# A gated cross-attention and channel-mixing block: the opening in another order, and position weights transposed window by window

## The edit

On all engines, step 0 and its special cases are taken out of the loop, which now starts at step 1, and the same work is written out as a prelude in another order. On TensorE the wo product of batch 0 follows its attention at once, and the keys and queries of batch 1 stand behind it; batch 1's values stand behind batch 0's first two hidden blocks. The position weights are transposed only in their windows, into two banks in place of four. Batch 0's denominator is finished chunk by chunk (`weigh_first`). The low parts of w2 (units 4 and 5) and of batch 1's embedding go from VectorE to GpSimd, the latter by way of a ScalarE copy of the raw values into `xk`; the scaling of the `far` masks goes from VectorE to ScalarE. SyncE loads batch 1's x and ctx ahead of the row constants. The steps from 1 on keep their order. A helper `unit_low(u)` on GpSimd is new, and each unit's low part has a semaphore of its own. The diff, cut:

```diff
@@ -273,12 +275,12 @@

-            for n in range(BATCH):
+            for n in range(1, BATCH):
                 step(n, n % 2)

         def ew_window(j):

-            return bank(2 + j // 2, j % 2)[:, window(j):window(j) + WIN]
+            return pair(2)[:, j * WIN:(j + 1) * WIN]

...
@@ -336,19 +338,24 @@
             load_ctx(0, 0)
             load_unit(sp, 0)
             sp.dma_start(vec, A_vec).then_inc(vec_landed, 16)
+            load_x(1)
+            load_ctx(1, 1)
             sp.dma_start(far_in, A_far).then_inc(far_landed, 16)
             for k, row in ((4, bv_rows), (2, bo_rows), (0, gamma_t), (0, gamma_rows), (1, beta_t), (3, bias_rows)):
                 sp.dma_start(row, A_rows[:, k * D:(k + 1) * D]).then_inc(rows_landed, 16)
-            load_x(1)
-            load_ctx(1, 1)

             for u in (2, 3):
-                sp.wait_ge(w_lo_done, u - 1)
+                sp.wait_ge(w_lo_done[u - 2], 1)
                 load_unit(sp, u)

             sp.wait_ge(pos_turned, 2)
             load_unit(sp, 4)
             load_unit(sp, 5)
+            load_x(2)
+            load_ctx(2, 0)
+            for u in (6, 7):
+                sp.wait_ge(w_lo_done[u - 2], 1)
+                load_unit(sp, u)

             def step(i, p):
                 if has(i - 1):
...
@@ -413,6 +416,10 @@

                 pool.wait_ge(a_scaled_done, n + 1)
                 add_row(a_rows[p], bias_rows, a_rows_done)
+
+            def unit_low(u):
+                pool.wait_ge(w_hi_done, u + 1)
+                pool.tensor_tensor(w_lo[u], stage[UNIT_STAGE[u]], f32(w_hi[u]), ALU.subtract).then_inc(w_lo_done[u], 1)
...
@@ -446,40 +453,44 @@
                 pool.wait_ge(pos_masked, 2 * u + 1)
                 pool.affine_select(out=v, in_=v, compare_op=ALU.is_gt, fill=0.0, base=BAND - 2 * u * P,
                                    pattern=[[-P, 2], [1, T]], channel_multiplier=-1).then_inc(pos_masked, 1)
+            stats("head", 1)
             emb_plus_bo(0, 0)
-            stats("head", 1)
             make_emb(pool, 1, 1)
+            ev_low(0)
+            low(pool, emb_lo, xk, emb_hi, emb_raw_done, 1, emb_lo_done)
+            unit_low(4)
+            emb_plus_bo(1, 1)
+            unit_low(5)
+            stats("mid", 0)
+            scale_a(0, 0)
+            stats("head", 2)
+            make_emb(pool, 2, 0)
+            pool.wait_ge(dve_const, 4)

...
@@ -767,41 +778,51 @@
             unit_low(0)
             pos_max(0)
             emb_low(0)
-            unit_low(1)
+            pos_max(1)
             head_stats(1)
             key_max(0)
-            pos_max(1)
+            unit_low(1)
             dve.wait_ge(const_set, 3)
             sum_keys(0)
-
-            dve.wait_ge(far_landed, 16)
-            dve.wait_ge(c_col_done, 2)
-            for a in range(TT):
-                v = tile(far_in, TT + a, FAR)
-                dve.tensor_scalar(v, v, c_col[:, a:a + 1], None, ALU.mult).then_inc(far_masked, 1)
+            for j in range(TT):
+                dve.wait_ge(ew_hi_done, j // 2 * 2 + 2)
+                dve.tensor_tensor(tile(ew_lo, j, WIN), ew_window(j), f32(tile(ew_hi, j, WIN)), ALU.subtract
+                                  ).then_inc(ew_lo_done, 1)
+            keys_low(0)
+            dve.wait_ge(far_hi_done, 1)
+            dve.tensor_tensor(far_c[32:64], bank(1, 1)[32:64], f32(far_c)[32:64], ALU.subtract).then_inc(far_lo_done, 1)
             keep_values(0, 3)
-
+            sums_low(0, 0)
+            weigh_values(0)
+            recip(0, 0)
+            sums_low(0, 1)
+            recip(0, 1)
+            make_y(0)
+            make_b1()
+            y_low(dve, 0)
+            unit_low(2)
+            first_attention_sum()
+            key_max(1)
+            normalise_mid(0)
+            unit_low(3)
+            a_low(0)
+            head_stats(2)
+            sum_keys(1)
+            hidden_low(0, 0)
             dve.wait_ge(act_const, 3)
-            dve.wait_ge(rows_landed, 16 * 6)
             dve.tensor_tensor(bias_rows, bias_rows, beta_t, ALU.add).then_inc(dve_const, 1)
             dve.tensor_scalar(gamma_t, gamma_t, gates[:, 0:1], None, ALU.mult).then_inc(dve_const, 1)
             dve.wait_ge(dve_const, 2)
             dve.tensor_scalar(beta_t, beta_t, gates[:, 0:1], None, ALU.mult).then_inc(dve_const, 1)
             dve.tensor_scalar(gates[:, 1:2], gates[:, 2:3], 0.5, None, ALU.mult).then_inc(dve_const, 1)
-            for j in range(TT):
-                if j == TT // 2:
-                    keys_low(0)
-                dve.wait_ge(ew_hi_done, j + 1)
-                dve.tensor_tensor(tile(ew_lo, j, WIN), ew_window(j), f32(tile(ew_hi, j, WIN)), ALU.subtract
-                                  ).then_inc(ew_lo_done, 1)
-            dve.wait_ge(far_hi_done, 1)
-            dve.tensor_tensor(far_c[32:64], bank(1, 1)[32:64], f32(far_c)[32:64], ALU.subtract).then_inc(far_lo_done, 1)
-            weigh_values(0)
+            hidden_low(0, 1)
+            keep_values(1)
+            keys_low(1)
+            weigh_values(1)
             dve.wait_ge(dve_const, 4)

             def step(i, p):
                 a, b, d, e = i - 2, i - 1, i + 1, i + 2
-                first = isinstance(i, int) and i == 0
                 sums_low(i, 0)
                 recip(i, 0)
                 sums_low(i, 1)
...
@@ -1047,80 +1039,86 @@
             act.activation(neg_bq, vec[:, C_BQ:C_BQ + DC], ACT.Copy, scale=-1.0).then_inc(act_const, 1)
             act.activation(gates[:, 0:1], vec[:, C_GX:C_GX + 1], ACT.Tanh).then_inc(act_const, 1)
             act.activation(gates[:, 2:3], vec[:, C_GF:C_GF + 1], ACT.Tanh).then_inc(act_const, 1)
-            unit_high(1)
-            act.wait_ge(far_landed, 16)
-            act.activation(tile_rows, far_in[:, 0:TT * FAR], ACT.Copy).then_inc(tile_rows_done, 1)
             for u in range(2):
                 act.wait_ge(pos_max_done, u + 1)
                 for a in range(2):
                     v = tile(stage[2 + u], a, T)
                     act.activation(v, v, ACT.Exp, bias=pos_nmax[:, 2 * u + a:2 * u + a + 1]).then_inc(pos_exp_done, 1)
                 if u == 0:
-                    unit_high(2)
-                    exp_keys(0)
+                    unit_high(1)
             act.wait_ge(c_col_done, 1)
             act.activation(c_col, pos_nmax, ACT.Exp).then_inc(c_col_done, 1)
+            exp_keys(0)
             act.wait_ge(act_const, 1)
-            exp_q(0, 2)
-            ek_high(0)
+            exp_q(0, 3)
+            act.wait_ge(far_landed, 16)
+            act.wait_ge(c_col_done, 2)
+            for a in range(TT):
+                v = tile(far_in, TT + a, FAR)
+                act.activation(v, v, ACT.Identity, scale=c_col[:, a:a + 1]).then_inc(far_masked, 1)
             for j in range(TT):
                 act.wait_ge(pos_turned, j // 2 + 1)
                 act.activation(tile(ew_hi, j, WIN), ew_window(j), ACT.Copy).then_inc(ew_hi_done, 1)
+            ek_high(0)
             act.wait_ge(far_turned, 1)
             act.activation(far_c[0:FAR], bank(1, 1)[0:FAR], ACT.Copy).then_inc(far_hi_done, 1)
             normalise("head", 1, x_in)
             sums_high(0, 0)
+            act.activation(tile_rows, far_in[:, 0:TT * FAR], ACT.Copy).then_inc(tile_rows_done, 1)
             ev_high(0)
+            act.wait_ge(v_done, 1)
+            emb_high(1)
+            act.activation(xk, pair(0), ACT.Copy).then_inc(emb_raw_done, 1)
+            sums_high(0, 1)
+            unit_high(2)
             unit_high(3)
+            unit_high(4)
+            unit_high(5)
+            y_high(0)
+            normalise("mid", 0, res)
+            exp_keys(1)
+            a_high(0)
+            exp_q(1, 3)
+            normalise("head", 2, x_in)
+            hidden_high(0, 0)
+            hidden_high(0, 1)
+            ek_high(1)
+            sums_high(1, 0)
+            ev_high(1)

             def step(i, p):
                 a, b, d, e = i - 2, i - 1, i + 1, i + 2
-                first = isinstance(i, int) and i == 0
-                if first:
-                    unit_high(4)
                 if has(d):
                     after(act, v_done, d)
                     emb_high(d)
                 sums_high(i, 1)
-                if isinstance(i, int) and i == 1:
+                if i == 1:
                     unit_high(6)
                     unit_high(7)
                 if has(a):
                     mixed_high(a)
-                if first:
-                    unit_high(5)
-                if has(a):
                     mixed_r_high(a)
                     relu_k(a)
                 y_high(i)
                 if has(a):
                     square_high(a)
                     tanh_r(a)
-                if first:
-                    exp_q(d)
-                if has(d) and not first:
+                if has(d):
                     exp_keys(d)
-                if has(b):
-                    hidden_high(b, 2)
...
@@ -1296,15 +1287,29 @@
```

(190 more changed lines are left out.)

39 lines of the change are left out of this document (14 added, 25 removed).

## What the kernel has to compute

```python
emb  = layernorm(x) + ctx
q, k, v = emb @ wq + bq, emb @ wk + bk, emb @ wv + bv
w    = pos_bias * (|t - j| < 64)
ek   = exp(k - max_t k);  ew = exp(w - max_j w)
y    = sigmoid(q) * (ew @ (ek * v)) / (ew @ ek)
a    = LN(y @ wo + bo + emb)
x1   = x + tanh(g_xattn) * LN(relu(a @ w1 + b1) @ w2 + b2 + a)
n    = layernorm(x1);  prev = n shifted by one row
xr, xk = mu_r * n + (1 - mu_r) * prev, mu_k * n + (1 - mu_k) * prev
out  = x1 + tanh(g_ffn) * sigmoid(xr @ Wr.T) * (relu(xk @ Wk.T) ** 2 @ Wv.T)
```

## The kernel as it stood

| | before |
|---|---|
| median of 3 runs (range) | 499.77 us (498.74 to 501.34) |
| profiled execution: time, span | 500.23 us, 498.1 us |
| mean granted TensorE clock | 0.979 of full |
| busy: PE, PEld, DVE | 457.2 (92%), 414.4 (83%), 394.7 us (79%) |
| busy: ACT, POOL | 238.3 (48%), 247.3 us (50%) |

### Profiler output for the unedited kernel

The page is one execution under the profiler, slowest core; times in us unless marked ns, Lnnn a source line. Parts: engine busy times, 40 slices in busy tenths (PEclk is TensorE's granted clock), DMA queues, the critical chain, the costliest instruction groups (busy, mean ns, idle before and its releaser), DMA issues.

```text
span 498.1 us, 8043 instructions
## 1 busy us (share of the span) xinstructions
PE 457.2 (92%) x3012; PEld 414.4 (83%) x3012; DVE 394.7 (79%) x732; ACT 238.3 (48%) x366; POOL 247.3 (50%) x227
## 2 busy tenths in 40 slices
PE   1977979989999999999999999999999998989765
PEld 1776859878989899899989898899989897978765
DVE  4796578998795989599887989598849976686867
ACT  3581174355347362746447543736364634445423
POOL 2631053184359614974468534971575436562510
PEclk9998989999999999999999999999999999999979
DMA  8630131012000220022001210021000200020002
GB/s 293 214 124 5 39 106 48 1 43 86 1 0 7 78 87 1 0 86 86 1 0 43 67 63 1 1 84 43 2 0 1 86 1 1 2 82 4 0 1 86
DMA packets 21894, 23.35 MB, mean 47 GB/s; under 512 B 992, under 2 KB 20960, under 8 KB 21856
## 3 DMA queue, kind: packets, MB, share of 16 engines
q1 hardware_dynamic: 20768, 21.26, 13.2%
q10 hardware_dynamic: 1088, 1.57, 0.9%
HBM read 18.64 MB, written 4.19 MB: 46 GB/s over the span
## 4 chain that ended last, share of the span: by engine, by line
PE 51%; issue 16%; POOL 13%; DVE 13%; ACT 3%; DMA 3%; ACTq 0%; POOLq 0%; DVEq 0%
PE ps L1152 46%; DVE y L600 5%; POOL hid_lo L217 3%; PE ps L1158 3%; POOL xk_lo L217 2%; DMA hid<-in_wo 2%; DVE xk L668 2%; POOL a_rows L399 2%; DVE y L597 1%; PE ps L1167 1%; POOL x_beta L399 1%; ACT xk_hi L983 1%; DMA x_in<-in_x 1%; DVE hid_lo L749 1%; DVE norm L649 1%
## 5 line engine op out<-in xcount | busy, mean ns | idle before, releaser
L1152 PE MATMUL ps<-w_hi,hid_hi 128*128 128x256 f32 x320 | 79.9, 287 | 3.0 <-DVE y L607 1.7
L1152 PE MATMUL ps<-w_lo,hid_hi 128*128 128x256 f32 x320 | 78.4, 281 | 0.0
L749 DVE SCALAR_TENSOR_TENSOR hid_lo<-ps,neg_b,hid 128x512 fp32r<-128x512 f32 x64 | 44.1, 739 | 42.8 <-ACT hid L1028 42.8
L1152 PEld LDWEIGHTS ps<-w_hi,hid_hi 128*128 128x128 f32 x320 | 60.3, 188 | 5.8 <-DVE y L607 3.6
L1152 PEld LDWEIGHTS ps<-w_lo,hid_hi 128*128 128x128 f32 x320 | 60.3, 188 | 0.2
L600 DVE RECIPROCAL y<-y 128x512 f32<-128x512 f32 x16 | 53.6, 3353 | 0.6
L1152 PE MATMUL ps<-a_hi,w_hi 128*128 128x512 f32 x128 | 51.8, 405 | 1.6 <-ACT a_hi L1011 1.6
L1022 ACT ACTIVATE hid_hi<-ps,b 128x512 fp32r<-128x512 f32 x64 | 40.4, 685 | 23.5 <-PE ps L1152 23.5
L1152 PE MATMUL ps<-a_hi,w_lo 128*128 128x512 f32 x128 | 51.6, 403 | 0.0
L1152 PE MATMUL ps<-w_hi,hid_lo 128*128 128x256 f32 x320 | 45.6, 284 | 3.5 <-DVE hid_lo L749 2.3
L217 POOL TENSOR_TENSOR ev_lo<-res,ev_hi 128x1024 fp32r<-128x1024 f32 x8 | 19.0, 2377 | 56.2 <-ACT ev_hi L971 56.2
(11 more groups left out here) (206 smaller groups left out, 1271.9 us busy)
## 6 DMA issues: line engine op xcount, KB each, us to landing
x_in<-in_x SPq DMA_DIRECT2D x8, 512.0 KB, 4.5
emb<-in_ctx SPq DMA_DIRECT2D x8, 512.0 KB, 3.4
x_beta<-in_x SPq DMA_DIRECT2D x8, 512.0 KB, 3.5
out<-out_sb SPq DMA_DIRECT2D x7, 512.0 KB, 2.9
hid<-in_w SPq DMA_DIRECT2D x2, 512.0 KB, 5.8
x<-in_pos ACTq DMA_DIRECT2D x1, 512.0 KB, 7.6
out_sb<-in_pos ACTq DMA_DIRECT2D x1, 512.0 KB, 9.2
x<-in_w SPq DMA_DIRECT2D x1, 512.0 KB, 3.9
```

The lines of the kernel that those rows point to most:

```text
L749: dve.scalar_tensor_tensor(out=tile(hid_lo[q % 2], b, T), in0=bank(HP[q], b), scalar=neg_b1[:, m:m + 1], in1=tile(hid[q % 2], b, T), op0=A ...
L1152: return pe.matmul(o, s, m, start=start, stop=stop, skip_group_check=True)
```

## On the chip

Change in run time: -1.6%.

| | before | after |
|---|---|---|
| median | 499.25 us (498.21 to 501.34, 4 runs) | 491.56 us (490.83 to 492.87, 4 runs) |
| ratio to before, 95% interval | | 0.9844 (0.9803 to 0.9884) |
| profiled execution: time, span | 500.23 us, 498.1 us | 490.83 us, 489.1 us |
| mean granted TensorE clock | 0.979 | 0.982 |
| busy: PE, DVE, POOL | 457.2, 394.7, 247.3 us | 454.1, 394.0, 257.0 us |

The account below looks back on a forecast made before the run. The prediction took hand-overs to bound the opening and TensorE the rest from step 1 on. Gains of 4 (idle time), 2 (low clock) and 1.5 us (earlier start) sum to 7.5, giving 492.3 us, with 487.5 to 498.5 holding 8 times in 10.

Parts of the forecast that it names:

- 4 us of TensorE's idle time: From 30 to 80 us TensorE idles 8.3 us in hand-overs; 4 us of that were to go.
- 2 us of low clock: From 30 to 80 us the granted clock costs 5.1 us against full speed; 2 us of that were to go.
- an earlier start: Batch 0's attention was to start earlier, with six transposes fewer, for another 1.5 us.
- savings in the opening would reach the end: From step 1 on TensorE bounds the kernel and is unchanged, so the opening's saving should last to the end.
- the late second reciprocal: Batch 0's second reciprocal starts at 45.22 us and takes 3.35; TensorE's idle time was put down to VectorE's list.
- a first denominator chunk that comes late: Batch 0's attention: finishing this chunk early was to let the first reciprocal run under the second chunk; no separate size.
- a low part ahead of it: VectorE's list: the embedding's low part, the same size as the two of 1.22 us each, was to leave VectorE.
- The chunk-by-chunk denominator: Batch 0's attention: the first chunk finished early, so the first reciprocal runs under the second; no separate size.
- Keys and queries over the normalisation: Batch 1's keys and queries were to lie over batch 0's normalisation, where transposes waited 2.1 us.
- Waits that stay: TensorE was to keep waiting before the wo product (about 2 us), at the low values (1) and first hidden block (1).
- Low parts to GpSimd: Two low parts of 1.22 us each and the embedding's of the same size were to leave VectorE, busy 35.9 of 50.
- The other side: GpSimd late for batch 0's middle statistics or ScalarE for y's high part: 502 us; slower by over 0.5% had chance 0.07.

## Looking back

### Why the prediction was right, and which of its steps was not

**The size and its terms.** The forecast was 492.3 us, from 7.5 us of gain; the measured time is 491.56 us, a ratio of 0.9844 to the kernel before. The forecast took 4 us of TensorE's idle time off the stretch from 30 to 80 us, 2 us of low clock, and 1.5 us for an earlier start. The traces show 4.2 us of idle time (8.3 to 4.1), 1.7 us of low clock (5.1 to 3.4), and 1.8 us that are left of the 7.7 us by which step 1 starts earlier. That savings in the opening would reach the end, since TensorE bounds the later steps, held as well: step 1 begins 7.7 us and the profiled program ends 9.0 us earlier. Of the 1.8 us, 0.9 is less idle time ahead of 30 us (TensorE busy 17.35 in place of 16.47 us).

**Where the size was luck.** The sum came out nearer than its reasons. The forecast took 2 us off the low clock because it was lowest in the two stretches with most idle time. In the kernel after, all of the low clock between 30 and 80 us lies from 40 to 50 us (0.66), where TensorE is busy 9.40 of the 10 us. The 4 us of idle time, too, were the right total of partly wrong waits, as told below, and the earlier start, taken out of the changed kernel, cost 4.1 us where the forecast had 1.5.

**The main cause.** TensorE does its products in a better order. The 32 one-column products with beta moved from ahead of batch 0's numerator to behind it, where they lie under VectorE's second reciprocal; and keys and queries of batch 1 moved behind the wo product, where they cover the middle normalisation. With both put back in the changed kernel, and everything else of the change kept, the ratio to the kernel before is 0.9992 (0.9969 to 1.0015): 7.4 of the 7.7 us are gone. With only the beta products put back it is 0.9908, 3.2 us above the changed kernel; with only keys and queries put back 0.9941, 4.8 us above. Each of these three distances is uncertain by some 2.5 us. So within the interval nothing of the gain stands without these two moves. They are not all of it: they were not tried together in the kernel before, where the beta products alone brought 5.1 us (2.8 to 7.4), and in the changed kernel, with batch 0's values put back ahead of the position weights and both moves kept, 3.7 us of gain are left.

**The step that failed: what held the second reciprocal.** The forecast put the late second reciprocal, at 45.22 us, down to VectorE's own list: a first denominator chunk that comes late, and a low part ahead of it. But VectorE had waited 4.42 us there for the numerator's sums, and TensorE was late with them, most of all because of the beta products (3.63 us at 34.45). The traces part the 8.25 us by which the reciprocal starts earlier, 45.22 to 36.97, in four: 3.5 us are the beta products (34.45 to 37.94); 2.6 us TensorE's earlier arrival at that place (34.45 to 31.85); 1.0 us the first half of the numerator, which ran at the low clock before (most products 0.41 in place of 0.28 us); and 1.1 us the embedding's low part, which stood between the sums and the reciprocal at 43.36. So of the cause that the forecast named, the low part held, for 1.1 us. The forecast did not name the beta products at all. Moving nothing but them in the kernel before brought a ratio of 0.9898 (0.9852 to 0.9943). The chunk-by-chunk denominator, which the forecast named in their place, was not run by itself. The trace leaves it little: TensorE ends the first chunk at 30.34 us and the second at 32.02, and VectorE takes the first at 30.96, so with both chunks finished together the first reciprocal would start some 1.1 us later, of which VectorE's 0.77 us wait for the sums would take up most. That is an estimate from these rows. The total came out because it was taken from TensorE's idle time, not because of the cause given for it.

**Keys and queries over the normalisation.** The forecast put keys and queries of batch 1 over batch 0's normalisation, and this step held. TensorE's wait for batch 0's normalised rows went from 2.08 us to nothing, and with keys and queries put back ahead of the wo product it is 2.09 us again.

**Waits that stay.** The forecast left about 2 us before the wo product, 1 us at the low values and 1 us at the first hidden block. The traces show 0.55, 0.33 and 0.78 us. What fills the gap is a wait that was not foreseen: TensorE stands 1.93 us for `hid_lo`, the low part of the first hidden block, where 1.09 us stood before. In ScalarE's list batch 2's normalisation (2.08 us) stands ahead of the first hidden block, as it did before, but it now waits 3.72 us for its statistics:

```profile
61.26 2.08 ACT L903 ACTIVATE x_in<-x_in,nmr_head,rs_head 128x256 f32<-128x256 f32 x4 [3.72 <-POOL nmr_head L397]
```

The statistics are late because VectorE's list takes them behind the low part of the first hidden block's input (`a_lo`), where it took them ahead of it before. Before and after:

```profile
64.60 1.40 DVE L502 BATCH_NORM_STATS2 st_head<-x_in 128x6 f32<-128x256 f32 x4
...
66.34 1.19 DVE L733 TENSOR_TENSOR a_lo<-ps,a_hi 128x1024 fp32r<-128x1024 f32 x1
```

```profile
56.41 1.23 DVE L744 TENSOR_TENSOR a_lo<-ps,a_hi 128x1024 fp32r<-128x1024 f32 x1 [1.47 <-ACT a_hi L1003]
57.55 1.39 DVE L513 BATCH_NORM_STATS2 st_head<-x_in 128x6 f32<-128x256 f32 x4
```

From batch 0's normalised rows to the first `hid_lo` it is 12.1 us (53.02 to 65.14) where it was 9.9 (62.76 to 72.69). That is some 2 us that the new order gives back, and with both orders of TensorE undone in the changed kernel it makes a wait of 3.25 us. No run put the statistics back ahead.

**Low parts to GpSimd.** The forecast counted the low parts of w2 and of batch 1's embedding as room on VectorE. With the three low parts put back on VectorE the ratio is 0.9875, 1.5 us above the changed kernel, with overlapping intervals. It is at most a side gain.

**The earlier start.** The forecast gave the earlier start of the attention 1.5 us. With batch 0's values again ahead of the position weights the changed kernel loses 4.1 us (ratio 0.9926); with the beta products and keys and queries both put back, the early start brings nothing, as it ends in a 6.59 us wait of VectorE for the sums. The parts do not add: 3.2, 4.8 and 4.1 us are 12.1, not 7.7. Each of the three puts a wait back on the same chain, and a wait at one place can make slack at the next.

**The other side.** The forecast feared GpSimd late for batch 0's middle statistics, or ScalarE late for y's high part, for 502 us. Neither was. GpSimd had stood idle 4.35 us before those statistics. ScalarE's four conversions of weights were done at 39.73 us, 1.77 us before y's high part began.

### To carry to other kernels

When an engine waits for another's small result, read what the other engine did in the time just before it: a block that nobody needs soon, standing ahead of one that gates a long operation, can cost nearly its whole length (here 3.2 of 3.6 us) though the busy time of neither engine changes. Put such blocks where the waiting shows, and put independent work right behind the product that starts a chain through three engines. Price parts of a reordering together as well as one by one, as here the two alone were worth 3.2 and 4.8 us and both together 7.4 of the 7.7.

### What the runs showed of the hardware

**The low clock is a cost of its own, and it shifts with small edits.** In each of the eight profiles of this case TensorE's granted clock goes to half, the lower of its two levels (1.2 in place of 2.4 GHz), in one to three stretches between 26 and 80 us. In the kernel after, it is one:

```profile
41.00:42.00 1.00, 1.00 (x9) 0.81 0.02 8
42.00:44.00 2.00, 1.46 (x7) 0.50 0.00 0
44.00:46.00 2.00, 1.94 (x10) 0.50 0.03 8
46.00:48.00 2.00, 2.00 (x11) 0.50 0.00 0
48.00:49.00 1.00, 1.00 (x6) 0.78 0.00 0
```

Here it falls as the beta products end, with no idle time of TensorE over 0.5 us in the 5 us before; in the kernel before, it falls twice after waits of 3.09 and 2.08 us and once just after the beta products. In all eight profiles it falls during the beta products or within 1.6 us of their end, wherever they stand; no run left them out, so what made it fall is not shown. Twenty runs of the kernel before, one and the same program, differ too: spans from 495.9 us at a mean clock of 0.979 to 500.6 us at 0.971 to 0.973. The clock does not explain all of that spread, as two runs at 0.979 span 495.9 and 498.1 us. Nor does the column show every slow stretch: in the kernel before, the first 512-column products start 0.43 us apart from 13.9 to 16.8 us, as at the low level from 49 to 52 us, and 0.23 us apart from 18.3 us on, while the column says 1.00 from 10 to 30 us. The Trainium skill, "TensorE: Matmul & The Clock Gate", section "Part 1: The HAM clock gate (the "warmup" mystery)", puts the level down to how busy the array has been recently and knows the same two levels; the two levels agree with this trace, 0.50 and 1.00, and so do the falls after waits, while the fall at the beta products came without one.

**VectorE and GpSimd hold each other up.** A low part of w1 took VectorE 3.38 us where it takes 1.28 otherwise, and the low part of w2 that GpSimd did at the same time took 3.43 where it takes 2.36:

```profile
43.47 1.21 DVE L219 TENSOR_TENSOR ek_lo<-y,ek_hi 128x1024 fp32r<-128x1024 f32 x1
43.48 3.43 POOL L422 TENSOR_TENSOR w_lo<-out_sb,w_hi 128x1024 fp32r<-128x1024 f32 x1
44.61 3.38 DVE L591 SCALAR_TENSOR_TENSOR w_lo<-hid,vec,w_hi 128x1024 fp32r<-128x1024 f32 x1
```

The three add up one after the other: GpSimd's ends at 46.91, 1.07 us later than alone, and VectorE's at 47.99, 1.08 us after that. The Trainium skill, "SBUF — State Buffer", section "SBUF: two separate sides", says that the two engines share a pair of ports that one instruction holds alone until it is done, among them a VectorE instruction with two inputs in SBUF against a GpSimd one that reads SBUF, as these are; the times of this trace agree with that rule. So work moved to GpSimd is not free for VectorE: here the first half of batch 0's attention sum, next in VectorE's list, started at 47.91 us, 5.3 us after the wo product began (42.60). With the low parts back on VectorE the same low part of w1 took 1.28 us, and the sum started 3.1 us after the wo product began (44.68 to 47.75).
